# Wide cross attention: the context stored by feature and loaded straight into place, and the learned value folded in groups of 32 output rows

**Profile.** One profiled execution on the slowest core, in us unless ns is written; L12 is line 12 of the kernel. 1 busy time (PEld: TensorE's weight loads), 2 busy tenths in 40 slices (PEclk: granted clock), 3 DMA queues, 4 the chain that ended last, 5 costly groups with the idle time before them and its releaser, 6 DMA issues. The chain is left out here.

```text
span 2301.6 us, 47429 instructions
## 1 busy us (share of the span) xinstructions
PE 2164.1 (94%) x18946; PEld 1692.0 (74%) x18946; DVE 1244.9 (54%) x2696; ACT 938.6 (41%) x2580; POOL 319.4 (14%) x619
## 2 busy tenths in 40 slices
PE   7799999999988999999999999999999979898985
PEld 6688788878876777777777777777777766576653
DVE  6877867575732333333333333333333328888786
ACT  3344444445532433334343333433343335354442
POOL 1111111010101000000000000000000023333341
PEclk9899999999998999999999999999999989999997
DMA  7010000120006000000000300000000010000000
GB/s 246 4 34 12 22 25 21 28 90 6 10 15 238 15 0 14 14 14 14 11 2 15 74 15 7 7 14 14 14 14 0 6 33 1 10 15 6 5 6 10
DMA packets 60094, 63.08 MB, mean 27 GB/s; under 512 B 16000, under 2 KB 57024, under 8 KB 58304
## 3 DMA queue, kind: packets, MB, share of 16 engines
q1 hardware_dynamic: 59968, 61.29, 8.2%
HBM read 50.79 MB, written 10.49 MB: 27 GB/s over the span
## 5 line engine op out<-in xcount | busy, mean ns | idle before, releaser
L1446 ACT ACTIVATE l2a_exps<-l2a_ps_s,l2a_shift 128x65 f32<-128x65 f32 x512 | 153.9, 313 | 301.7 <-DVE l2a_shift L1506 301.7
L1435 ACT ACTIVATE l2a_qT<-l2a_ps_q,cols 128x256 f32<-128x256 f32 x256 | 107.3, 470 | 393.9 <-PE l2a_ps_q L1590 393.9
L1651 PE MATMUL l2a_ps_y<-shared,l2a_oT 128*128 128x256 f32 x1024 | 243.0, 380 | 0.2 <-ACT l2a_oT L1452 0.2
L1494 DVE TENSOR_SCALAR l2a_kT<-l2a_ps_k,cols 128x256 f32<-128x256 f32 x256 | 112.0, 479 | 168.8 <-PE l2a_ps_k L1590 168.8
L1651 PEld LDWEIGHTS l2a_ps_y<-shared,l2a_oT 128*128 128x128 f32 x1024 | 184.9, 191 | 20.4 <-ACT l2a_oT L1452 0.6
L1520 DVE COPY l2a_pT<-l2a_ps_p 64x256 f32<-64x256 f32 x256 | 107.9, 422 | 120.5 <-PE l2a_ps_p L1625 118.8
L1502 DVE TENSOR_REDUCE l2a_row_max<-l2a_ps_s 128x4 f32<-128x260 f32 x128 | 54.9, 429 | 191.6 <-PE l2a_ps_s L1613 191.6
L1409 POOL TENSOR_TENSOR l2a_learned<-l2a_exps,l2a_inv_sum 128x4 f32<-128x4 f32 x128 | 25.9, 202 | 874.0 <-DVE l2a_probs L1513 874.0
L1600 PE MATMUL l2a_ps_v<-shared,l2a_cT 128*128 128x512 f32 x256 | 128.0, 623 | 0.0
L1600 PE MATMUL l2a_ps_v<-l_wv,l2a_cT 128*128 128x512 f32 x256 | 126.1, 615 | 0.0
L1590 PEld LDWEIGHTS l2a_ps_k<-l2a_cT,shared 128*128 128x128 f32 x512 | 97.8, 191 | 38.2 <-issue 27.7
(11 more groups left out here) (270 smaller groups left out, 4474.9 us busy)
## 6 DMA issues: line engine op xcount, KB each, us to landing
f_c_tile<-in_ctx SPq DMA_DIRECT2D x16, 256.0 KB, 3.3
between<-f_final SPq DMA_DIRECT2D x16, 256.0 KB, 2.2
l2a_c_tile<-in_ctx SPq DMA_DIRECT2D x16, 256.0 KB, 2.8
shared<-in_l_wo SPq DMA_DIRECT2D x2, 2048.0 KB, 18.6
inside<-l2a_y_out SPq DMA_DIRECT2D x16, 256.0 KB, 2.2
f_x_tile<-in_x SPq DMA_DIRECT2D x8, 256.0 KB, 5.8
shared<-in_l_w SPq DMA_DIRECT2D x2, 1024.0 KB, 10.7
l_mlp_w<-in_l_mlp_w SPq DMA_DIRECT2D x2, 1024.0 KB, 10.5
```

What stands on the lines that cost most here:

```text
L1435: last = nc.scalar.activation(qT[:, n, :], ps_q[:, n * ROUND:(n + 1) * ROUND], ACT.Identity, bias=col(f"l2_bq{of(i) + 1}", 2 * p + n), sca ...
L1446: nc.scalar.activation(exps[:, m, :], ps_s[:, m * KEYS:(m + 1) * KEYS], ACT.Exp, bias=shift[:, m:m + 1], scale=scale, accum_out=row_sum[:, ...
L1494: last = nc.vector.tensor_scalar(kT[:, n, :, 0:SEQ], ps_k[:, n * ROUND:(n + 1) * ROUND].rearrange("d (m k) -> d m k", k=SEQ), col(f"l2_bk{ ...
L1651: nc.tensor.matmul(ps_y[:, u * DIM:(u + 1) * DIM], oT[:, n, u].rearrange("d b q -> d (b q)"), wo[of(i)][:, 2 * p + n, :], start=(p == 0 an ...
```

**Old kernel.**

- median of 3 runs: 2308.16 us (2303.92 to 2310.8)
- profiled execution: 2303.37 us, span 2301.6 us
- mean granted TensorE clock: 0.974
- PE busy: 94%
- DVE / ACT / POOL busy: 54% / 41% / 14%
- `wide_attentions`: about 690 to 1846 us of the span

**Computes.**

```python
def _cross_attention(q_in, kv_in, wq, bq, wk, bk, wv, bv, wo, bo, bias_k, bias_v):
    qh = (q_in @ wq + bq).reshape(b, q_len, H, K)
    kh = (kv_in @ wk + bk).reshape(b, t, H, K)
    vh = (kv_in @ wv + bv).reshape(b, t, H, K)
    kh = jnp.concatenate([kh, jnp.broadcast_to(bias_k, (b, 1, H, K))], axis=1)
    vh = jnp.concatenate([vh, jnp.broadcast_to(bias_v, (b, 1, H, K))], axis=1)
    weights = jax.nn.softmax(jnp.einsum('bqhk,bthk->bhqt', qh, kh) / scale, axis=-1)
    ctx = jnp.einsum('bhqt,bthk->bqhk', weights, vh).reshape(b, q_len, H * K)
    return ctx @ wo + bo
x = x + _cross_attention(layer_norm(x), context, ...)
```

**Modification.** The context is given to the program a second time, laid out by round with features first (ctxT: one row of 2 x 256 floats per partition and round). SP loads it straight to cT; c_tile, PE's transposes of the context, DVE's copies and their two semaphores are gone. The load for the next round waits for the last key projection of this one (k_in_psum) and comes after the load of x. The first value block of a round waits for the load and for the eviction of the block before. At the start PE makes the first values and keys before it transposes the normed x.

In the fold the stationary has 32 columns and head h goes to the group of 32 output rows h % 4, column h // 4; column 8 of each group is that of bv. `learned` and `gap_out` follow this layout, `gaps` has five DVE instructions for two, and gap_out is copied with all 128 rows.

```diff
@@ -1220,7 +1220,7 @@
         last.then_inc(self.hT_ready, 1)
 
 
-def wide_attentions(nc, x_ins, ctx, x_outs, w, first_wo_in, second_in, col, row, ident, prefetch, last_loads):
+def wide_attentions(nc, x_ins, ctxT, x_outs, w, first_wo_in, second_in, col, row, ident, prefetch, last_loads):
 
 
 
@@ -1250,7 +1250,7 @@
         NU, NB = 2, PER_TILE
         PAIR = HEADS // 2
         KEYS = SEQ + 1
-        ONES = 2 * HEADS
+        ONES, FOUR = 8, 4
         scale = WIDE ** -0.5
         wq, wk, wv, wo = ([w[f"l2_{n}{a + 1}"] for a in range(2)] for n in ("wq", "wk", "wv", "wo"))
         looped = [0]
@@ -1260,7 +1260,6 @@
             return i // ROUNDS if isinstance(i, int) else looped[0]
 
         x_tile = sb("x_tile", [P, 2, DIM])
-        c_tile = sb("c_tile", [P, 2, DIM])
         one = sb("one", [P, 1])
         cT = sb("cT", [P, DC, ROUND])
         qT = sb("qT", [P, 2, ROUND])
@@ -1278,7 +1277,7 @@
         oT = sb("oT", [P, 2, NU, NB, SEQ])
         res_b = sb("res_b", [P, 2, DIM])
         y_out = sb("y_out", [P, 2, DIM])
-        value_gap = sb("value_gap", [P, HEADS, ONES + 1])
+        value_gap = sb("value_gap", [P, HEADS, 32])
         gap_out = [sb(f"gap_out{a}", [P, DIM]) for a in range(2)]
         ps_q, ps_k, ps_v, ps_s, ps_p, ps_o, ps_y, ps_x = (bank(n) for n in "qkvspoyx")
         o_half = [ps_o[:, 0:ROUND], ps_p[:, ROUND:2 * ROUND]]
@@ -1291,8 +1290,6 @@
         folded_in_psum = sem("folded_in_psum")
         folded_ready = sem("folded_ready")
         vector_step = sem("vector_step")
-        cT_in_psum = sem("cT_in_psum")
-        cT_ready = sem("cT_ready")
         q_in_psum, q_ready = sem("q_in_psum"), sem("q_ready")
         k_in_psum, k_ready = sem("k_in_psum"), sem("k_ready")
         learned_key_ready = sem("learned_key_ready")
@@ -1352,21 +1349,27 @@
                 return i, g, b
             return (i + 1, g - 4, b) if more else None
 
+        def context_of(i):
+            first = i % ROUNDS * P if isinstance(i, int) else i * P - looped[0] * ROUNDS * P
+            return ctxT[bass.ds(first, P), :].rearrange("f (c t) -> f c t", c=DC)
+
         block = running.enter_context(nc.Block())
 
         @block.sync
         def _(sp):
             def body(i, more):
                 if more:
-                    sp.wait_ge(cT_in_psum, count(i, 1, 0))
+                    sp.wait_ge(res_b_ready, count(i, 2, 1))
                     sp.nop()
-                    sp.dma_start(c_tile[:], rows_of(ctx, i + 1)).then_inc(c_loaded, 16)
-                    sp.wait_ge(res_b_ready, count(i, 2, 1))
                     sp.wait_ge(norm.xn_ready, count(i, 2, 1))
                     if of(i + 1):
+                        sp.nop()
                         sp.wait_ge(stored, (i + 1) * 16 - (ROUNDS - 2) * 16)
                     sp.nop()
                     sp.dma_start(x_tile[:], rows_of(x_ins[of(i + 1)], i + 1)).then_inc(x_loaded, 16)
+                    sp.wait_ge(k_in_psum, per_pair(i, PAIR - 1))
+                    sp.nop()
+                    sp.dma_start(cT[:], context_of(i + 1)).then_inc(c_loaded, 16)
                 if isinstance(i, int) and i == ROUNDS - 1:
                     sp.wait_ge(q_in_psum, PAIR * ROUNDS)
                     sp.wait_ge(v_in_psum, 2 * 4 * ROUNDS)
@@ -1376,7 +1379,7 @@
                 sp.nop()
                 sp.dma_start(rows_of(x_outs[of(i)], i), y_out[:]).then_inc(stored, 16)
 
-            sp.dma_start(c_tile[:], rows_of(ctx, 0)).then_inc(c_loaded, 16)
+            sp.dma_start(cT[:], context_of(0)).then_inc(c_loaded, 16)
             sp.dma_start(x_tile[:], rows_of(x_ins[0], 0)).then_inc(x_loaded, 16)
             sp.sem_inc(stored, 16)
             prefetch(sp)
@@ -1392,7 +1395,7 @@
                 nc.gpsimd.memset(gap_out[a][:], 0.0).then_inc(set_up, 1)
             nc.gpsimd.memset(learned[:], 0.0).then_inc(set_up, 1)
             pool.wait_ge(set_up, 6)
-            nc.gpsimd.memset(learned[:, :, ONES:ONES + 1], 1.0).then_inc(set_up, 1)
+            nc.gpsimd.memset(learned[:, :, ONES:P:32], 1.0).then_inc(set_up, 1)
             pool.wait_ge(set_up, 7)
             norm.inverse_deviations(pool, 0)
 
@@ -1406,7 +1409,8 @@
                 pool.wait_ge(p_ready, per_pair(i, p))
                 if p == 0 and (not isinstance(i, int) or i):
                     pool.wait_ge(learnedT_in_psum, count(i - 1, 1, 0))
-                nc.gpsimd.tensor_tensor(learned[:, :, 2 * p:2 * p + 2].rearrange("q u h -> q h u"),
+                at = 32 * (2 * p % FOUR) + 2 * p // FOUR
+                nc.gpsimd.tensor_tensor(learned[:, :, at:at + 33:32].rearrange("q u h -> q h u"),
                                         exps[:, :, SEQ].rearrange("q (h u) -> q h u", u=NU),
                                         inv_sum[:].rearrange("q (h u) -> q h u", u=NU), ALU.mult).then_inc(learned_ready, 1)
 
@@ -1481,13 +1485,6 @@
         def _(dve):
             links = Links(vector_step, dve, 2 * PAIR)
 
-            def context(r):
-                dve.wait_ge(cT_in_psum, count(r, 1, 0))
-                for c in range(DC):
-                    last = nc.vector.tensor_copy(cT[:, c, :].rearrange("f (b u t) -> f u b t", b=NB, u=NU),
-                                                 ps_v[:, c * ROUND:(c + 1) * ROUND].rearrange("f (u b t) -> f u b t", b=NB, u=NU))
-                last.then_inc(cT_ready, 1)
-
             def keys(i, p):
                 dve.wait_ge(k_in_psum, per_pair(i, p))
                 for n in range(2):
@@ -1533,8 +1530,6 @@
             def slot(i, j, made, attended, projected, more):
                 if made:
                     keys(*made)
-                if j == 5 and more:
-                    context(i + 1)
                 if attended:
                     probs_transposed(*attended)
                 if made:
@@ -1548,7 +1543,7 @@
                 if j == -1:
                     dve.wait_ge(set_up, 7)
                     dve.wait_ge(folded_in_psum, 1)
-                    nc.vector.tensor_copy(gap_out[0][0:ONES + 1, :], ps_y[0:ONES + 1, 0:DIM]).then_inc(folded_ready, 1)
+                    nc.vector.tensor_copy(gap_out[0][:], ps_y[:, 0:DIM]).then_inc(folded_ready, 1)
                     dve.wait_ge(folded_ready, 1)
                     dve.sem_inc(sums_read, 1)
                 if isinstance(i, int) and i == ROUNDS - 1:
@@ -1556,33 +1551,23 @@
                         gaps(1)
                     elif j == 2:
                         dve.wait_ge(folded_in_psum, 2)
-                        nc.vector.tensor_copy(gap_out[1][0:ONES + 1, :], ps_x[0:ONES + 1, 0:DIM]).then_inc(folded_ready, 1)
-
-            gap_columns = value_gap[:].rearrange("p h m -> p (h m)")
+                        nc.vector.tensor_copy(gap_out[1][:], ps_x[:, 0:DIM]).then_inc(folded_ready, 1)
 
             def gaps(a):
                 bias_v, bv = (col(f"l2_bias_v{a + 1}", 0, HEADS), col(f"l2_bv{a + 1}", 0, HEADS))
-                nc.vector.tensor_tensor(gap_columns[:, 0:(HEADS - 1) * (ONES + 2) + 1:ONES + 2], bias_v, bv, ALU.subtract
-                                        ).then_inc(gap_ready, 1)
-                nc.vector.tensor_copy(gap_columns[:, ONES:HEADS * (ONES + 1):ONES + 1], bv).then_inc(gap_ready, 1)
+                for row_of in range(FOUR):
+                    four = slice(FOUR * row_of, FOUR * (row_of + 1))
+                    nc.vector.tensor_tensor(value_gap[:, four, row_of], bias_v[:, four], bv[:, four], ALU.subtract).then_inc(gap_ready, 1)
+                nc.vector.tensor_copy(value_gap[:, :, ONES], bv).then_inc(gap_ready, 1)
 
             dve.wait_ge(set_up, 3)
             gaps(0)
             norm.variances(dve, 0)
             norm.normalised(dve, 0)
-            context(0)
             slots(dve, slot, lambda i, more: add_residual(i))
 
         @block.tensor
         def _(pe):
-            def context(r):
-                pe.wait_ge(c_loaded, count(r, 1, 0) * 16)
-                for c in range(DC):
-                    for u in range(2):
-                        last = nc.tensor.transpose(ps_v[:, c * ROUND + u * P:c * ROUND + (u + 1) * P],
-                                                   c_tile[:, u, c * P:(c + 1) * P], ident)
-                last.then_inc(cT_in_psum, 1)
-
             def project(ps, weights, p, moving, ready):
                 for n in range(2):
                     h = 2 * p + n
@@ -1593,8 +1578,8 @@
 
             def values(i, g, b):
                 if (g, b) == (0, 0):
-                    pe.wait_ge(cT_ready, count(i, 1, 0))
-                else:
+                    pe.wait_ge(c_loaded, count(i, 1, 0) * 16)
+                if (g, b) != (0, 0) or not isinstance(i, int) or i:
                     pe.wait_ge(v_ready, value_event(i, g, b) - 1)
                 for k in range(DC):
                     last = nc.tensor.matmul(ps_v[:], cT[:, k, b * P:(b + 1) * P],
@@ -1666,13 +1651,13 @@
 
             def slot(i, j, made, attended, projected, more):
                 if made:
```

(19 more changed lines are left out.)

**Estimate beforehand.** PE was taken to bound the kernel, busy 94% of the span. Transposes 6.4, folds 10.3 and start 2.3 sum to 19.0 us off the 2308.16 median: 2289.2 us, range 2281 to 2299.

**Effect.** The kernel now needs 0.91% less time.

The changed kernel takes 2287.48 us in the median of 4 runs (2283.7 to 2288.91), beside 2308.5 us for the kernel before: ratio 0.9909, 95% interval 0.9889 to 0.9929. Forecast were 2289.2 us and a range of 2281 to 2299. A second measurement gave 2288.84 against 2306.19, ratio 0.9924 (0.9909 to 0.9940). The profiled execution took 2283.7 us, with a span of 2281.8.

The account below looks back on a forecast made before the run.

Parts of the forecast that it names:

- Transposes: Context transposes leaving PE in rounds 1 to 15: 0.43 us each, 15 x 0.43 = 6.4 us saved.
- The load's place: Context load issued after the round's last key projection: landing 2.8 us, margin 2.3 us, cost 0.
- rival B: New load late in every round, PE waiting at first values: slower by 15 x (landing - 5.1); chance 0.05.
- Folds: Two folds on PE, four column groups overlapping: 7.02 to 1.89 us each, 10.3 us saved for both.
- The own range: Whole kernel: terms from 15.3 to 21.7 us saved, so 2286.5 to 2292.9, widened to 2282 to 2296 us.
- the bound from rows: Saving per fold on PE: bounds 0 (no overlap) and 7.02 x 3/4 = 5.27 us; 5.13 taken.
- The start: Start of wide attentions, values and keys before x's transposes: queries 2.3 us earlier, bounds -0.6 and +4.7.
- Sum: Whole kernel: 6.4 + 10.3 + 2.3 = 19.0 us saved, giving 2289.2 us from the median 2308.16.
- the spread of three executions: How the three runs before stand to their median, -4.2 to +2.6 us, used to widen the range.
- a sign of being wrong: Recurrent stage after 1845 us, untouched by the change, taking another time than before; nothing in the prediction foresaw it.

Follow-up runs that it names:

- folds only: The kernel before with only the new 32-column fold and its layout, context still transposed: 2290.88 us against 2305.89, ratio 0.9929; again 2291.78 us, 0.9933.
- the context alone: The changed kernel with the old fold of 33 columns: 2296.93 us, ratio 0.9963; again 2294.95 us, ratio 0.9959.

**Why the prediction was right.**

Point by point. **Transposes:** from the first fold to the second PE took 723.73 to 1233.54 us before and 713.71 to 1220.46 now, 509.81 and 506.75: 3.06 us for seven slots, 0.44 each, as priced; from the keys behind the second fold to the last keys of the stage (1829.19 us before, 1807.46 now) it is 3.50 us for eight. **The load's place:** its issue came 0.15 us behind DVE's start on the same semaphore (0.18 taken), landings are 2.5 to 2.7 us (2.8 taken, bounds 2.1 and 11.2); the cover was real, and the runs with later waits found its end where it was put: 1.7 us later free, 4.8 us later not. What the prediction got wrong is rival B's price, 15 times the excess: the clock added a third to it. **Folds:** 1.86 and 1.87 us for 1.89. The recurrent stage's row was the right one to take, and the mechanism was right: four groups at once, each at 0.216 us. The speed-up is 7.02 / 1.86 = 3.8. The change of form at both ends costs what it did: weight loads idle 0.76 us on entering and 0.41 on leaving, with 32 columns as with 33. The Trainium skill (TensorE: Matmul & The Clock Gate, Measured speedup vs the span model) has 3.07 for four row groups, and 2.3 us was the estimate from it. No run here uses row groups; for four column groups it is too low. The own range took its low end from that estimate, 9.5, though the bound from rows stood at 0. **The start:** 2.06 us won for 2.3 taken. The term that was off is values and keys, 6.49 us from 690.58 to 697.07 for 6.1; from there to the queries it was 1.71 for 1.78. That term follows the clock: in the run with the old fold the same instructions took 4.96 us (690.51 to 695.47). The prediction took the clock's course over from the kernel before, where it rose 12.1 us behind the issue and not 8.8. So the single value is in part luck, within a range that was right to be wide. **Sum:** 19.0 forecast; 2.06 + 10.31 + 6.5 = 18.9 by these rows, 18.4 in the wide attentions as a whole. From the last keys to the last y_out 0.4 us are lost again, in the last slots, where PE waits and the clock falls both before and after (0.84 from 1836 to 1847 us, 0.83 from 1816 to 1826).

The median moved by 21.0 us in the first measurement and 17.4 in the second. The forecast lies between them, and in the traces the wide attentions took 1136.9 us both times, so the difference lies outside them. The prediction had that only as the spread of three executions, and named another time of the recurrent stage as a sign of being wrong. That sign came: 457.1 us behind the last y_out where it was 455.6. But this part takes 455.5 and 457.0 us in two executions of one program, folds only, so it was a bad sign and says nothing against the change.

**What to carry to other kernels.**

Where one engine is busy all the time, price an edit by the distance between starts on that engine, and look for the new form elsewhere in the same trace: both terms came out within 2% that way. Where matmuls have 32 output rows or fewer, let each go to another group of rows than the one before, not group by group: with all four in turn a fold took 1.86 us, group by group 4.52. When a load is moved into a short cover, move its wait still later once: it shows how much cover is left, and what a miss costs with the clock in it. And where untouched stages move the whole time by some us, compare the changed stage in the traces, and the granted clock of every execution.

**What the runs showed of the hardware.**

- With 32-column stationaries and 256 moving float32 columns 32 PE instructions took 1.86 us with four groups in turn, 2.75 with two alternating and 4.52 group by group; the 33-column form took 7.02. Within one group they start 0.216 us apart, and the next group's first starts beside the fifth of a group's eight.
- Idle gaps of 2.4 us on a PE otherwise always busy: behind 7 of 15 the granted clock fell, to 0.66 over 5 us where the stretch took in the whole fall. Over 15 rounds this cost 11.3 us.
- The same work ahead of the wide attentions took 687.6 to 695.8 us in fourteen profiled executions of ten programs, in which that stage isn't touched, at a granted clock of 0.98 at the one end and 0.97 at the other.
- At the start of the wide attentions the first queries moved with the end of the low level. In two executions of the folds alone it ended 12.1 and 9.3 us behind the issue of the first load, and the queries came after 13.10 and 11.68 us; in two of the context alone 5.6 and 8.9, and 9.35 and 11.12 us.
